# The split of the row maxima: scratch in a PSUM bank, two splits a few stages later

## What was changed

The two scratch tiles mm and mres in SBUF go. The joined maxima ("high") and what is left after the first bf16 part ("low") are kept in the PSUM bank that the unit mts of the same set and chunk will use, and VectorE waits for that bank ahead of the split. The arithmetic is the same. In the list of stages the first m_split0 moves seven words on, to behind the hs ahead of the fill, hs, mts0 that follow, and the second m_split1 moves five words on; the first m_split1 and the last m_split0 stay where they are.

```diff
-m_split0 hv pv*2 max_h h_pv max_h h_pv hs fill hs mts0 fill h_lnd hv*2 hs*3 fill max_h*5 h_ln fill hs max_h h_root
+hv pv*2 max_h h_pv max_h h_pv hs m_split0 fill hs mts0 fill h_lnd hv*2 hs*3 fill max_h*5 h_ln fill hs max_h h_root
...
-max1 hm_split h_root h_inv h_cosh max1*2 pv*2 fill mth max0*2 oev_h max0 max1 mb*2 m_split1 h_lnd mb pv mb max0*3
+max1 hm_split h_root h_inv h_cosh max1*2 pv*2 fill mth max0*2 oev_h max0 max1 mb*2 h_lnd mb pv mb max0*2 m_split1 max0
 h_cosh mts1 max0 ot h_inv*2 ...
...
-        mm = sb("mm", [P, N_STD, NB])
-        mres = sb("mres", [P, N_STD, NB])
...
-                    nc.vector.tensor_reduce(mm[:, h, t], mx[:, :, h, t].rearrange("p k h t -> p h t k"), AX.X, ALU.max).then_inc(m_step[i], 1)
+
+                    v = ("mts", i, c)
+                    bank_free(e, v)
+                    n = len(STD_SETS[i]) * HB
+                    high, low = (misc(v)[:, n * j:n * j + n].rearrange("p (h t) -> p h t", t=HB) for j in range(2))
+                    nc.vector.tensor_reduce(high, mx[:, :, h, t].rearrange("p k h t -> p h t k"), AX.X, ALU.max
+                                            ).then_inc(m_step[i], 1)
                     e.wait_ge(m_step[i], 4 * c + 1)
-                    nc.vector.tensor_scalar(parts[0], mm[:, h, t], -1.0, None, ALU.mult).then_inc(m_step[i], 1)
+                    nc.vector.tensor_scalar(parts[0], high, -1.0, None, ALU.mult).then_inc(m_step[i], 1)
                     e.wait_ge(m_step[i], 4 * c + 2)
-                    nc.vector.scalar_tensor_tensor(mres[:, h, t], mm[:, h, t], -1.0, parts[0], ALU.mult,
-                                                   ALU.subtract).then_inc(m_step[i], 1)
+                    nc.vector.scalar_tensor_tensor(low, high, -1.0, parts[0], ALU.mult, ALU.subtract).then_inc(m_step[i], 1)
                     e.wait_ge(m_step[i], 4 * c + 3)
-                    nc.vector.tensor_copy(parts[1], mres[:, h, t]).then_inc(m_step[i], 1)
+                    nc.vector.tensor_copy(parts[1], low).then_inc(m_step[i], 1)
                     e.wait_ge(m_step[i], 4 * c + 4)
-                    nc.vector.tensor_tensor(parts[2], mres[:, h, t], parts[1], ALU.subtract).then_inc(msp_ready[i], 1)
+                    nc.vector.tensor_tensor(parts[2], low, parts[1], ALU.subtract).then_inc(msp_ready[i], 1)
```

## The program it belongs to

```python
def _sdpa(q, k, v, scale):
    scores = jnp.einsum('bhtd,bhsd->bhts', q, k) * scale + _causal_bias(...)
    return jnp.einsum('bhts,bhsd->bhtd', jax.nn.softmax(scores, axis=-1), v)

outs.append(_sdpa(q[:, :N1], k[:, :N1], v[:, :N1], 1.0 / math.sqrt(HD)))
outs.append(_hyp_attn(q[:, N1:N1 + N2], k[:, N1:N1 + N2], v[:, N1:N1 + N2], curvature))
outs.append(_sdpa(qn, kn, v[:, N1 + N2:], math.sqrt(HD)))
...
x = x + _layernorm(attention(_layernorm(x)))
x = x + _layernorm(ffn(_layernorm(x)))
```

## Baseline

| what | value |
|---|---|
| time, median of 3 | 248.45 us (248.42 to 251.32) |
| profiled execution, its time | 248.75 us |
| its span, slowest core | 247.0 us (243.5 to 247.0 over the cores) |
| busy share of the span: VectorE, ScalarE, TensorE, GpSimd | 77%, 79%, 71%, 60% |
| ScalarE busy, 172 to 179 us | 7.00 of 7.00 us |
| ScalarE busy, 179 to 183 us | 2.52 of 4.00 us |
| ScalarE busy, 183 to 187 us | 0.00 of 4.00 us |
| ScalarE busy, 187 to 193 us | 5.32 of 6.00 us |
| ScalarE busy, 193 to 218 us | 24.85 of 25.00 us |

### One profiled run, no edit

How to read it: one execution, slowest core, us unless ns; L and a number is a source line. 1 busy time by engine, 2 the same in 40 slices (tenths; PEclk the granted TensorE clock), 3 DMA queues, 4 the chain that set the end, 5 groups by cost and what they waited for, 6 DMA issues and landing times.

```text
span 247.0 us, 3781 instructions; the slowest of 8 cores (243.5 to 247.0 us)
## 1 busy us (share of the span) xinstructions
PE 176.5 (71%) x1108; PEld 82.6 (33%) x1122; DVE 190.1 (77%) x467; ACT 196.3 (79%) x225; POOL 147.5 (60%) x125
## 2 busy tenths in 40 slices
PE   0453824768689877778687788798639778985892
PEld 0323603224333422223233224232205222742591
DVE  3278999898989587997999899888867865349715
ACT  2486857697599897999999999999946999982632
POOL 8675080898658969795042559870890879682001
PEclk9995895556999999999999956999988999999578
DMA  3820144304104300000000000000000000000101
GB/s 81 238 8 7 53 134 128 102 3 172 52 2 112 82 0 0 3 0 0 5 0 0 5 0 1 0 3 0 0 3 3 0 0 3 0 4 0 42 0 44
DMA packets 6085, 7.97 MB, mean 32 GB/s; under 512 B 810, under 2 KB 5106, under 8 KB 5778
## 3 DMA queue, kind: packets, MB, share of 16 engines
q1 hardware_dynamic: 6066, 7.73, 11.0%
HBM read 5.56 MB, written 2.10 MB: 31 GB/s over the span
## 4 chain that ended last, share of the span: by engine, by line
DVE 40%; PE 37%; ACT 10%; issue 8%; DMA 3%; POOL 1%; SPq 1%; DVEq 0%; ACTq 0%; another core or an unknown queue 0%
DVE mx L1229 12%; PE psO L734 12%; PE psM L783 6%; PE psS L721 5%; ACT Pt L895 4%; DVE Rt L1114 4%; PE psM L703 3%; DVE Ut L1107 3%; PE psM L840 3%; DMA kc<-consts 3%; DVE early L1107 2%; PE psS L762 2%; PE psM L752 2%; DVE xn L1089 2%; DVE msp L1278 1%
## 5 line engine op out<-in xcount | busy, mean ns | idle before, releaser
L1229 DVE TENSOR_REDUCE mx<-psM 128x1 f32<-128x512 f32 (+4 forms) x96 | 59.3, 653 | 7.6 <-PE psM L787 3.9
L895 ACT ACTIVATE Pt<-psS 128x1024 f32<-128x1024 f32 (+2 forms) x60 | 53.6, 938 | 11.0 <-PE psS L724 8.0
L783 PE MATMUL psM<-KA,QA 128*128 128x512 bf16 (+3 forms) x114 | 35.6, 358 | 19.1 <-DVE mx L1229 11.6
L494 POOL TENSOR_TENSOR Rt<-Rt,Ut 128x2048 f32<-128x2048 f32 (+1 forms) x6 | 22.9, 3809 | 30.0 <-ACT Rt L907 30.0
L721 PE MATMUL psS<-QA,KA 128*128 128x512 bf16 (+3 forms) x139 | 35.4, 341 | 3.7 <-ACT Pt L895 2.9
L538 POOL TENSOR_TENSOR Rt<-Rt,mB 128x2048 f32<-128x2048 f32 (+3 forms) x10 | 33.5, 3348 | 5.2 <-DVE mB L1269 2.7
L734 PE MATMUL psO<-Pt,V 128*32 128x512 f32 (+3 forms) x288 | 28.9, 498 | 1.1 <-issue 0.5
L783 PEld LDWEIGHTS psM<-KA,QA 128*128 128x128 bf16 x120 | 10.8, 102 | 47.6 <-DVE mx L1229 31.2
L531 POOL TENSOR_SCALAR Rt<-Rt,rcv 128x512 f32<-128x512 f32 (+3 forms) x36 | 22.4, 622 | 4.8 <-ACT Rt L911 2.0
L494 POOL TENSOR_TENSOR Rt<-Rt,early 128x1536 f32<-128x1536 f32 (+2 forms) x6 | 18.5, 3088 | 9.2 <-ACT Rt L907 9.2
L721 PEld LDWEIGHTS psS<-QA,KA 128*128 128x128 bf16 x144 | 13.0, 100 | 22.8 <-ACT Pt L895 8.8
(11 more groups left out here) (165 smaller groups left out, 368.7 us busy)
## 6 DMA issues: line engine op xcount, KB each, us to landing
QA<-q_parts SPq DMA_DIRECT2D x6, 192.0 KB
KA<-k_parts SPq DMA_DIRECT2D x6, 192.0 KB
q_parts<-sp SPq DMA_DIRECT2D x2, 384.0 KB, 2.6
k_parts<-sp SPq DMA_DIRECT2D x2, 384.0 KB, 2.9
QA<-q_parts SPq DMA_DIRECT2D x6, 96.0 KB
KA<-k_parts SPq DMA_DIRECT2D x6, 96.0 KB
x<-x SPq DMA_DIRECT2D x2, 256.0 KB, 4.9
w_sb<-w SPq DMA_DIRECT2D x2, 256.0 KB, 7.3
```

Source lines behind the costliest of these rows:

```text
L494: engine.tensor_tensor(tile(k), tile(k), Ut[k % 2][:, :, 0:span(k)[1]], ALU.add).then_inc(pass_done_by, 1)
L783: last = nc.tensor.matmul(o[:, s - s0, :], queries(s, P * tb, P), KA[:, kh, s, 0:kn], start=s == s0, stop=not diag, skip_group_check=True)
L895: nc.scalar.activation(Pt[:, n % PR, hr[0]:hr[1], 0:w], scores_of(i, hr[1] - hr[0], w), ACT.Exp).then_inc(s_free[i % 2], 1)
L1229: nc.vector.tensor_reduce(mx[:, kh, i0:i0 + ns, tb], misc(u)[:, 0:ns * kn].rearrange("p (s k) -> p s k", s=ns), AX.X, ALU.max if s0 < N_ST ...
```

## Forecast, written ahead of the run

Where the change acts, ScalarE was taken to bound the kernel, fed through VectorE and TensorE. 248.45 - 2.95 (last split's hold) - 0.6 (shorter pause and cast) + 0.4 (middle split) = 245.3 us; predicted 245.2 us, range 243.0 to 248.0.

## Timing with the edit

Run time went up by 0.98%.

The kernel after takes 250.94 us (median; 249.65 to 252.16) against 248.44 us before: 1.0098 times, with a 95% interval of 1.0083 to 1.0113. The kernel after is slower by 1%, where faster by 1.3% was forecast. The profiled execution has a span of 248.3 us on the slowest core (246.4 to 248.3 over the cores).

What follows compares the result with a forecast made beforehand.

Steps and rivals of the forecast that it cites:

- The hold at the last split: Last split's first write into msp: 3.14 us, held by GpSimd, falls to 0.19 with its source in PSUM, giving 2.95 us.
- the 0.6 us for a shorter pause of TensorE and a shorter cast behind the write: At the last split: some 0.6 us more gained as TensorE pauses for less time and the cast is held less.
- the holds that would go: Last split's write loses 2.95 us on the path; middle split of four heads about 1.4 us, hidden by TensorE's other work.
- the middle split of four heads: Now just ahead of its transposes; of about 1 us of small operations, perhaps 0.4 us reaches ScalarE as a loss.
- nothing for the other: Split of two heads: its move shifts 1 us of VectorE work and was called neutral.
- the way to the other side: Late splits make TensorE wait about 1 us twice, starving ScalarE; freed 3 us only meet GpSimd's next pass: 249.3 us.

## Looking back

### Why the prediction was wrong

**The main cause.** The change lost 2.5 us because it delayed an operation that it does not touch by 0.08 us. The first split of the two-head set now waits for its PSUM bank as well, and the small operations behind it start 0.08 us later, 0.07 us of it by the wait. The last of these, the subtraction that writes the third bf16 part of the hyperbolic maxima, used to start 0.02 us ahead of a GpSimd addition; it now starts 0.06 us behind it, is held until the addition ends and takes 2.37 us instead of 0.23 us, on all eight cores. With nothing but that wait made twice in the old kernel, the write took 2.40 us and the kernel 254.97 us against 248.51 us. With the first split alone put back to SBUF, and that wait gone, the new kernel took 245.97 us instead of 250.94 us.

**The hold at the last split: right, somewhat under-sized.** The prediction read the 3.14 us of one write as a hold by GpSimd, expected it to go once the source was in PSUM, and put the gain at 3.55 us. The write took 0.23 us inside a GpSimd addition of the same length, ScalarE's idle time fell from 5.70 to 0.84 us, and with the last split alone in PSUM the kernel took 243.83 us, 4.7 us less than before (3.3 to 6.6). The term that was too small is the 0.6 us for a shorter pause of TensorE and a shorter cast behind the write; no row shown with the prediction gives it. The cast gave 0.3 us (0.51 to 0.23). From the transposes of the last split to ScalarE's next exponential it took 4.11 us before and takes 2.48 us now: behind its wait of 4.91 us TensorE ran at a mean granted clock of 0.57 from 183 to 187 us, and behind the wait of 1.67 us it stays at 1.00. These are the two stretches, before and after (busy time and count of PE, PEld, DVE, ACT and POOL, then the granted clock, DMA share, GB/s):

```profile
183.00:187.00 4.00, 3.89 (x22) 1.85 (x23) 1.36 (x3) 0.00 (x0) 1.80 (x3) 0.57 0.03 8
```

```profile
185.50:188.50 3.00, 2.61 (x27) 1.67 (x28) 1.54 (x4) 2.16 (x3) 2.90 (x2) 1.00 0.03 6
```

The Trainium skill, "SBUF — State Buffer", section "Who interferes with whom", says that VectorE and GpSimd take a shared pair of ports by an exclusive lock, which the first to issue keeps for its whole instruction. This trace agrees: out of SBUF the write began 0.35 us behind GpSimd's addition and took 3.14 us, until the addition ended; out of PSUM it took 0.23 us.

**The step that failed: only the changed operations were looked at for holds.** The prediction listed the holds that would go, and asked of the splits that had none only how much VectorE time they moved. The split at 69 us, which does not move, got no term at all, so its part of the sum was nothing; it measured 5.0 us (250.94 us against 245.97 us with that split put back). In the kernel before a GpSimd pass starts there 0.02 us behind the last of the four operations that follow the split, so a later start could only lose. The same section of the Trainium skill says that a VectorE instruction with two SBUF inputs contends with a GpSimd instruction that reads SBUF. The subtraction has two SBUF inputs, and this trace agrees: 0.23 us when it starts ahead, 2.37 us when it starts behind.

**Why 2.1 us of hold became 5.** TensorE waited 2.16 us for that write and its granted clock then fell to 0.50 (1.2 GHz); its matmuls of 512 columns into psM went from 0.39 to 0.61 us, and ScalarE waited 4.24 us for scores. One core of the old kernel with the doubled wait, with the same hold of 2.39 us, was back at a clock of 1.00 in the stretch from 75 to 80 us, where the other seven had 0.50: there ScalarE's exponentials came 2.8 us late instead of 5.2 to 5.7 us. The hold and the short slow stretch so cost 2.8 us together, and the long slow stretch another 2.4 to 2.9 us. That TensorE's idle time brings the slow clock rests on the count of cores: it fell there on all 16 profiled cores with the hold, and on 1 of 24 without it. On that one, in the old kernel with the last split alone in PSUM, the slow clock by itself cost 2.6 us.

**The moved splits: the sign right, the size wrong.** The prediction gave 0.4 us for the middle split of four heads, which now stands just ahead of its transposes, and nothing for the other. TensorE waits 1.53 us and 1.45 us at the two, and with the first split put back the new kernel is 2.1 us over the old one with the last split alone in PSUM. The middle split's write, which was held and took 1.59 us, takes 0.23 us now; what that gave was not measured by itself.

**The account.** From the runs: -4.7 us for the last split (243.83 - 248.51), +2.1 us for the two moved ones (245.97 - 243.83), +5.0 us for the first (250.94 - 245.97). That these add up to +2.4 us, against 2.5 us measured, is no test of the parts, as each difference starts from the kernel at which the one before it ends; and the first two parts shift against each other with the spread of the 243.83 us. What was forecast as the way to the other side, a wait for the moved splits that eats the gain, is the smaller part; the larger one was not among the rivals.

### What to carry to other kernels

Where VectorE and GpSimd run side by side, look for small VectorE operations of the kinds held here (a subtraction of two SBUF inputs, a scaling from SBUF to SBUF) that only just start ahead of a long GpSimd pass: a delay of less than 0.1 us ahead of them can cost the whole pass. List such near misses for every operation behind the edit on the same engine, not only for the operations that the edit changes. A gain found in one stretch is best put in by itself: the last split alone in PSUM was 2% faster, the whole change 1% slower.

### What the runs showed of the hardware that was not expected

- A wait of VectorE for a semaphore count that has long been reached is not free. Made twice, such a wait took the distance between two small VectorE operations from 0.12 to 0.19 us: the first had overlapped the second by 0.05 us, and no longer did. The Trainium skill, "Perfetto Trace Analysis", section "Identifying Dependency Chains", says that an instruction that waits on several engines may have EventSemaphore instructions put ahead of it. Here the two waits were on one semaphore, and the trace shows such an instruction, 64 ns ahead of the split's first operation, in the kernel after, and none there in the kernel before.
- Who starts first decided by tens of nanoseconds: 15 to 26 ns ahead of GpSimd the write into hsp took 0.23 to 0.24 us and GpSimd's addition 2.39 us; 44 to 67 ns behind, 2.37 to 2.40 us and 2.35 us.
- Cores with the same hold came out of the slow clock at different times, 3 of 16 before 75 us and 13 after 80 us, and their third exponentials came 2.8 us or 5.2 to 5.7 us late.
